# One column of the first layer: which engine sums slots 2 and 3, with new places for its sum, one load and one cast

## The edit

Slots 2 and 3 leave TensorE's list of pairs, so VectorE sums the column of slots 2, 3 and 4 where it did slot 4 alone. The column sum of phase 0 now lies in the tile of the hidden layer (not in use until slot 26) and that of phase 1 in a tile of its own, and the final sum of phase 0 is done ahead of slot 25 in place of slot 20. ScalarE issues the load of the column's weights ahead of two others, and makes the high part of the fifth piece of weights ahead of its first check of low bits, not behind it.

```diff
-PE_PAIRS = {3 * KS + 1: (0, 2), 15 * KS: (12,)}
+PE_PAIRS = {3 * KS + 1: (0,), 15 * KS: (12,)}
 PE_PSQ = {s + h for firsts in PE_PAIRS.values() for s in firsts for h in range(2)}
...
 PSQ_FIRST = 38
 LAST_CHECKS = 37
 LOW_SUM = 38
+PSQ_SUM = 25
 PE_FLAG = 36
...
         def tile_place(k):
             return k // KC * KC + KC - 1 - k % KC
+
+        psq_first = hidden0.rearrange("p i n -> p (i n)").rearrange("p (k n) -> p k n", n=WIDE)
         def acc_bank(phase, m, b):
...
             dve.wait_ge(mix_step[1], step + 3)
             nc.vector.tensor_scalar(halves, halves, 0.0, 1.0, ALU.max, ALU.min).then_inc(hidden0_ready[1], 1)
-        def dve_drain(dve, phase, drained):
+        def psq_sums(run):
+            return psq_first if run == 0 else psq_acc
+
+        def dve_drain(dve, phase, drained, run):
             b = PSQ_BANKS[phase]
-            acc = psq_acc[:, 0].rearrange("p (b n) -> p b n", n=COLS)
+            acc = psq_sums(run)[:, 0].rearrange("p (b n) -> p b n", n=COLS)
             nc.vector.tensor_tensor(acc, bank[:, b:b + BLKS, :], acc, ALU.add).then_inc(drained, 1)
         def dve_psq_sum(dve, phase, run):
-            nc.vector.tensor_tensor(psq_acc[:, 0], psq_acc[:, 0], psq_acc[:, 1], ALU.add).then_inc(psq_step[run], 1)
+            acc = psq_sums(run)
+            nc.vector.tensor_tensor(acc[:, 0], acc[:, 0], acc[:, 1], ALU.add).then_inc(psq_step[run], 1)
             dve.wait_ge(psq_step[run], 1)
-            sides = psq_acc[:, 0].rearrange("p (b c n) -> p b c n", c=2, n=BLOCK)
-            total = psq_acc[:, 1, 0:UNIT].rearrange("p (b n) -> p b n", n=BLOCK)
+            sides = acc[:, 0].rearrange("p (b c n) -> p b c n", c=2, n=BLOCK)
+            total = acc[:, 1, 0:UNIT].rearrange("p (b n) -> p b n", n=BLOCK)
             nc.vector.scalar_tensor_tensor(total, sides[:, :, 0, :], psq_bias[:, 0:1], sides[:, :, 1, :],
                                            ALU.add, ALU.add).then_inc(psq_step[run], 1)
             dve.wait_ge(psq_step[run], 2)
             nc.vector.scalar_tensor_tensor(psq[:, :], side[:, phase * UNIT:(phase + 1) * UNIT], 0.5,
-                                           psq_acc[:, 1, 0:UNIT], ALU.subtract, ALU.mult).then_inc(psq_ready[run], 1)
+                                           acc[:, 1, 0:UNIT], ALU.subtract, ALU.mult).then_inc(psq_ready[run], 1)
         def dve_hidden1(dve, run):
...
                 act.wait_ge(slab_landed if part == 0 else w_first_landed[part - 1], 16)
                 nc.scalar.copy(w_hi[:, FIRST_TILES[part]], first_raw(part)).then_inc(hi_first_ready, 1)
+            act.dma_start(con[:, C_WP:C_ALL], wp).then_inc(wp_landed, 16)
             act.dma_start(x_raw[:, 0, 0, COLS:WIDE], head_part(head, "block")).then_inc(x_block_landed[0], 16)
             act.dma_start(first_raw(1), head_part(head, "w1")).then_inc(w_first_landed[0], 16)
-            act.dma_start(con[:, C_WP:C_ALL], wp).then_inc(wp_landed, 16)
-            for part in range(4):
+            for part in range(len(FIRST_TILES)):
                 first_hi_part(part)
             for s in range(1, SLOTS):
                 for m in range(MT):
...
                     hi_part((s + 1) // CH_SLOTS)
                 if s % 2 == 1 and s < PER:
                     check_low_bits(s // 2)
-                if s == 1:
-                    first_hi_part(4)
             act.wait_ge(flag_ready, 1)
             general = act.value_load(flag[0:1, 0:1], min_val=0, max_val=1)
...
                 first = s in FIRST_PSQ
                 for kk in range(KS):
                     before = KS * psq_before(s) + kk
-                    acc, weight = psq_acc[:, kk], con[:, C_WP + s % PER * KS + kk:C_WP + s % PER * KS + kk + 1]
+                    acc, weight = psq_sums(s // PER)[:, kk], con[:, C_WP + s % PER * KS + kk:C_WP + s % PER * KS + kk + 1]
                     if before >= KS:
                         dve.wait_ge(psq_added, before - KS + 1)
                     if first:
...
                     set_up_psq()
                 if t == 3 * KS:
                     first_lo_part(4).then_inc(lo_ready, 1)
-            wait_landed(dve, FIRST - 1)
-            add_psq(FIRST - 1)
+            for s in range(2, FIRST):
+                wait_landed(dve, s)
+                add_psq(s)
             for s in range(FIRST, SLOTS):
                 if FIRST < s < PER and s % CH_SLOTS == 0:
...
                 if s == DVE_DRAIN:
                     dve.wait_ge(psq_taken, PAIRS)
                     dve.wait_ge(psq_added, KS * psq_before(s) - 1)
-                    dve_drain(dve, 0, psq_drained)
+                    dve_drain(dve, 0, psq_drained, 0)
                     dve.wait_ge(psq_drained, 1)
-                if s == PER:
+                if s == PSQ_SUM:
                     dve.wait_ge(side_landed, 16)
-                    dve.wait_ge(psq_added, KS * psq_before(s))
+                    dve.wait_ge(psq_added, KS * psq_before(PER))
                     dve.wait_ge(con_landed, 16)
                     nc.vector.tensor_scalar(psq_bias[:, :], con[:, C_BP:C_BP + 1], 2.0, None,
                                             ALU.mult).then_inc(psq_bias_ready, 1)
                     dve.wait_ge(psq_bias_ready, 1)
                     dve_psq_sum(dve, 0, 0)
+                    dve.wait_ge(psq_ready[0], 1)
                 if s == LOW_SUM:
                     dve.wait_ge(low_checked, SLOTS // 2)
                     nc.vector.reduce_sum(low_sum[:, :], low_sums[:, :], AXIS_X).then_inc(low_sum_ready, 1)
...
                     if s == DVE_MIX[m]:
                         dve.wait_ge(main_done, PER)
                         dve_mix(dve, 0, m, 0, BLKS, 0, m)
-                if s == PER:
-                    dve.wait_ge(psq_ready[0], 1)
                 if s not in PE_PSQ:
                     wait_landed(dve, s)
                     add_psq(s)
```

More of the change, by code:

```diff
@@ L705, in _ @@
                     dve.wait_ge(g_zeroed, (2 * MT + BLKS + 1) * (phase + 1))
-                    dve_drain(dve, phase, g_drained)
+                    dve_drain(dve, phase, g_drained, 2)
                     dve.wait_ge(g_drained, phase + 1)
```

## The computation

```python
wp = wfts @ ft_w.T + ft_b            # 1024 x 257
bp = bfts @ ft_w.T + ft_b
w, wpsqt = (wp[:, :256], wp[:, 256:])
b, bpsqt = (bp[:, :256], bp[:, 256:])
acc = stm * concat([w, b]) + (1 - stm) * concat([b, w])
x = crelu(acc)                       # 1024 x 512
x = crelu(x @ l1_w.T + l1_b)         # 1024 x 32
x = crelu(x @ l2_w.T + l2_b)
x = x @ l3_w.T + l3_b
return x + (wpsqt + bpsqt) * (stm - 0.5)
```

## Where the time went without the edit

| | |
|---|---|
| time, median of 3 (lowest, highest) | 164.3 us (164.06, 165.08) |
| the profiled execution: its time, its span | 163.81 us, 162.0 us |
| TensorE (PE) busy | 157.6 us, 97% of the span |
| VectorE (DVE) busy | 143.6 us, 89% |
| ScalarE (ACT) busy | 120.7 us, 75% |
| granted TensorE clock, mean | 0.997 |
| column sums by VectorE (L602) | 64 operations, 78.0 us |
| casts of whole slots by VectorE (L590) | 16, 19.5 us |

### Its profile

The page is one execution under the profiler, slowest core; times in us unless marked ns, Lnnn a source line. Parts: engine busy times, 40 slices in busy tenths (PEclk is TensorE's granted clock), DMA queues, the critical chain, the costliest instruction groups (busy, mean ns, idle before and its releaser), DMA issues.

```text
span 162.0 us, 2111 instructions
## 1 busy us (share of the span) xinstructions
PE 157.6 (97%) x797; PEld 125.1 (77%) x797; DVE 143.6 (89%) x160; ACT 120.7 (75%) x76; POOL 1.7 (1%) x9
## 2 busy tenths in 40 slices
PE   8799999999999999999999999999999999999993
PEld 2577688888888886888888888888888888788871
DVE  0559596999994999999999999999999999979992
ACT  3337698999999996989999999999595995400000
POOL 4000000000000000000000000000000000000000
PEclk9999999999999999999999999999999999999998
DMA  4999999999999996999999998799098800000000
GB/s 163 387 413 410 418 415 414 428 420 419 420 420 410 410 424 235 415 425 423 388 403 427 405 398 305 259 328 421 32 344 324 368 4 0 2 0 4 0 4 1
DMA packets 8955, 48.12 MB, mean 297 GB/s; under 512 B 1128, under 2 KB 1392, under 8 KB 4464
## 3 DMA queue, kind: packets, MB, share of 16 engines
q1 hardware_dynamic: 8504, 47.56, 73.5%
q10 hardware_dynamic: 440, 0.42, 0.8%
HBM read 47.97 MB, written 0.00 MB: 296 GB/s over the span
## 4 chain that ended last, share of the span: by engine, by line
DVE 33%; issue 18%; PE 1%; DVEq 0%
DVE psq_acc L602 12%; DVE x_cast L590 7%; DVE hidden L342 2%; DVE diff L338 2%; DVE black L339 2%; DVE psq_acc L354 2%; DVE hidden L344 1%; DVE psq_acc L358 1%; DVE diff L307 1%; DVE diff L311 1%; DVE hidden L313 1%; DVE hidden L315 1%; DVE psq L361 0%; DVE psq_acc L600 0%; PE bank L414 0%
## 5 line engine op out<-in xcount | busy, mean ns | idle before, releaser
L738 PE MATMUL bank<-x_cast,w_hi 128*128 128x512 f32 x320 | 100.2, 391 | 1.1 <-DVE x_cast L632 1.0
L738 PE MATMUL bank<-x_cast,w_lo 128*128 128x512 f32 x320 | 99.6, 389 | 0.0
L602 DVE SCALAR_TENSOR_TENSOR psq_acc<-raw,con,psq_acc 128x1024 f32<-128x1024 f32 x64 | 78.0, 1279 | 0.2 <-DMA raw<-x 0.2
L528 ACT ACTIVATE shared<-raw 128x4096 uint8<-128x4096 uint16 x20 | 72.3, 3617 | 0.2
L738 PEld LDWEIGHTS bank<-x_cast,w_hi 128*128 128x128 f32 x320 | 59.6, 188 | 15.6 <-issue 2.1
L738 PEld LDWEIGHTS bank<-x_cast,w_lo 128*128 128x128 f32 x320 | 60.1, 188 | 12.7
L535 ACT CAST x_cast<-raw 128x2048 fp32r<-128x2048 f32 x19 | 36.2, 1908 | 9.6 <-PE bank L738 6.8
L590 DVE CAST x_cast<-raw 128x2048 fp32r<-128x2048 f32 x16 | 19.5, 1221 | 0.8 <-DMA raw<-x 0.8
L582 DVE TENSOR_TENSOR w_lo<-raw,w_hi 128x1024 fp32r<-128x1024 f32 x8 | 9.8, 1221 | 4.9 <-ACT w_hi L519 4.9
L632 DVE CAST x_cast<-raw 128x1024 fp32r<-128x1024 f32 (+1 forms) x13 | 7.1, 567 | 7.7 <-DMA raw<-head 7.6
L574 ACT ACTIVATE shared<-bank,con 128x128 f32<-128x128 f32 x1 | 0.4, 367 | 17.7 <-PE bank L434 17.7
(11 more groups left out here) (54 smaller groups left out, 37.0 us busy)
## 6 DMA issues: line engine op xcount, KB each, us to landing
raw<-x SPq DMA_DIRECT2D x35, 1024.0 KB, 8.0
raw<-head SPq DMA_DIRECT2D x8, 512.0 KB, 8.6
raw<-w SPq DMA_DIRECT2D x8, 512.0 KB, 8.9
raw<-head SPq DMA_DIRECT2D x5, 256.0 KB, 5.2
side<-stm SPq DMA_DIRECT2D x1, 512.0 KB, 8.3
raw<-head SPq DMA_DIRECT2D x1, 384.0 KB, 3.9
raw<-head ACTq DMA_DIRECT2D x1, 256.0 KB, 4.1
con<-consts SPq DMA_DIRECT2D x1, 229.0 KB, 7.9
```

What stands on the lines that cost most here:

```text
L528: nc.scalar.activation(low_bits[:, :, :], words.rearrange("p k (n h) -> p k n h", h=2)[:, :, :, 0], ACT.Copy, accum_out=low_sums[:, pair:p ...
L602: done = nc.vector.scalar_tensor_tensor(acc, x_raw[:, s % RING, kk], weight, acc, ALU.mult, ALU.add)
L738: return nc.tensor.matmul(bank[:, acc_bank(s // PER, m, b), :], (w_hi, w_lo)[part][:, tile_place(k), m * P:(m + 1) * P], x_cast[:, s % CAS ...
```

## Timing with the edit

Run time went up by 3.1%.

| | before | after |
|---|---|---|
| time, median of 4 runs each (lowest, highest) | 164.69 us (164.06, 165.28) | 169.07 us (168.67, 170.35) |
| the profiled execution: its time, its span | 163.81 us, 162.0 us | 169.36 us, 167.6 us |
| granted TensorE clock, mean | 0.997 | 0.987 |
| TensorE, VectorE, ScalarE busy | 157.6, 143.6, 120.7 us | 159.9, 148.2, 121.0 us |

The kernel became slower: ratio 1.0313, 95% interval 1.0285 to 1.0342, which on 164.69 us is 4.7 to 5.6 us. The granted clock is the share of its full speed at which TensorE was let run.

The account below looks back on a forecast made before the run. The prediction took TensorE as the bound where the change acts, with VectorE feeding it with nothing to spare. It summed 164.3 + 2.9 (late slot 6, saved 0.5 counted) - 0.1 (end) = 167.1 us, range 166.0 to 168.8.

Parts of the forecast that it names:

- The direction: Whole kernel: slower by over 1%, chance 0.87; within 1% 0.10, faster by over 1% 0.03.
- the wait: TensorE ahead of slot 6: stands still about 3.4 us, begins near 32.1 instead of 29.24, 2.9 us late.
- VectorE's chain from 21.13 us: VectorE ahead of slot 6: multiplications and sums to 29.7, low part and cast to about 32.1; four added sums cost 4.8 us.
- no second wait follows: After slot 6: VectorE takes about 7.1 us for two slots with weights, TensorE 7.3, so no second stall.
- The clock: TensorE behind slot 6: products run without a wait for data to the last; no term for a slower clock.
- The start: Earlier load of the column's weights touches only the start; TensorE's delay vanishes in the stall, VectorE reaches 21.13 as before.
- The end and the moved sum: Kernel's end: VectorE loses less than TensorE, some 0.1 us gained; moving the final sum from slot 20 to 25 removes no work.
- the forecast gain of 0.1 us: At the end: VectorE's later idle time (2.07 us ahead of one low part) absorbs delay, bringing some 0.1 us.
- The way to the other side: VectorE reaches the column sums far earlier than 21.13, stall stays near 0.6 us: 164.1 us; no separate chance given.
- the idle time that could take up work: VectorE ahead of slot 6: idle time of 1.12, 0.17 and 0.20, with overlaps, absorbs about 1.7 us of the sums.

## Review

### Why the prediction was wrong

The direction and the wait held. A clock that falls with the wait was not in the sum, nor was a delay of VectorE at the start, and so the size did not hold: 167.1 us was forecast, with a range up to 168.8, and 169.07 was measured, 4.4 to 5.6 us above the kernel before in place of 2.8.

**The main cause.** TensorE takes the inputs slot by slot, 256 features each, and needs VectorE's cast of slot 6 before it can begin that slot. In the kernel before, VectorE ended this cast with 0.26 us to spare; the change puts four column sums (parts of the layer's 257th output) of 1.2 us each into VectorE's program ahead of it. TensorE stands still for 3.2 us, and this wait makes its clock fall to half for the work that follows. With these sums left to no engine, and the load of the column's weights put back, the kernel took 164.18 us in place of 168.52: the sums, with the wait and the clock that they bring, are nearly the whole loss. With all sums in, the load put back, and TensorE's idle time filled by 13 products of constants, it took 167.0 us, 2.85 us above the kernel before: that is the wait, less the pair of column products that TensorE no longer does. Without the products of constants it took 168.52: some 1.5 us are the clock.

**The wait: right.** The prediction added up VectorE's chain from 21.13 us (two multiplications, six sums, low part, cast) to 32.1 us and had TensorE begin slot 6 2.9 us late. With the load of the column's weights put back to its old place, slot 6 began at 32.00, 2.76 us late, after a wait of 3.19 us (3.4 forecast). That it isn't won back, and that no second wait follows, held too: in the changed kernel the last product is as late at the end (160.21 against 154.64, 5.57 us) as the sixth group of two products of slot 6 was (5.55 us).

**The clock: the step that failed.** The prediction took TensorE's products behind the wait at their pace of before, two in 0.62 us, and gave no reason. In the changed kernel they took 1.06 us, at a granted clock of 0.50 from 34 to 37 us, after the engine had been idle from 29.9 to 33.15; that lost 1.64 us in the trace. With the load put back, slot 6 began at 32.00 without and at 32.10 with products in the idle time, and these kept the clock at 1.00 and gave back 1.5 us (168.52 to 167.0). In the changed kernel they gave back 1.8 us (169.07 to 167.28), of which a part may be an earlier landing at the start. No later wait took up the loss, so it went to the end unhidden. The Trainium skill, page "TensorE: Matmul & The Clock Gate", section "HAM oscillation — how this bites in real kernels", tells of waits for data behind which the products begin at the low clock; the trace of the kernel with the load put back agrees, with 0.50 from the first product on after a wait of 3.19 us.

**The start: a smaller step that failed.** The prediction said that the earlier load of the column's weights touches only the start, and that a delay of TensorE there vanishes in the wait. The second half is true, but the delay was also VectorE's, and VectorE's chain is what the wait is made of. The second piece of weights landed at 7.87 us in place of 5.89, VectorE's low part of it came later, and the column sums began at 22.15 in place of 21.13: 1.02 us in the trace. By the medians it is less, 0.55 us (169.07 against 168.52 with the load put back), and 0.3 us between the two kernels with filled idle time (167.28 against 167.0). In the trace of the former of these two the piece landed at 6.97 us, and the sums began at 21.34 against 21.10, so the delay is not the same in every execution. In the kernel before the same edit made no difference to the median (164.23 against 164.07 us, ratio 0.9989 to 1.0025), although in its one trace TensorE came to the column's products 0.84 us later; why is not shown. The share of the start, 0.3 to 1.0 us, isn't settled better than that.

**The end and the moved sum: no size.** The last mix began 0.43 us behind the last product, against 0.45 before, so the forecast gain of 0.1 us was at most 0.02. (The prediction put the last product near 154.9; its row runs from 154.64 to 155.03, which changes no term.) With the column sums of slots 2 and 3 left out and the load put back, what remains of the change, the saved pair, the moved final sum, its new tile and the earlier piece of weights, made no measurable difference together (ratio 0.997 to 1.0014).

**The way to the other side**, a time near that of the kernel before, was that VectorE would reach the sums far earlier than 21.13; in every trace of a kernel with the four sums it reached them at 21.00 or later.

### What to carry to other kernels

Before moving work to an engine that is "89% busy", look at what it must deliver next and how long ahead of its use: here the slack was 0.26 us, and the idle time that could take up work (about 1.7 us) was smaller than the work (4.8 us); with two sums more ahead of the cast in place of four (the other two done by no engine), and the load put back, the loss was 0.4 us in place of 4.4. When a forecast contains a wait on TensorE like this one of 3.2 us, price the products behind it at the low clock too (1.4 to 1.6 us here), or fill the wait. And follow a delay at the start on every engine it reaches, not only on the one that bounds the kernel before, since the change may have made another one the bound.

### What the hardware showed that was not expected

A load of 20 KB issued first on ScalarE's queue moved landings on both queues: SyncE's first load, from 4.72 us to 3.89 (3.71 in the kernel before with only this edit), and the second piece of weights, from 5.89 to 7.87 (7.75; 6.97 in an execution of the changed kernel with products in the wait). That loads issued by different engines share the same DMA engines and interleave is stated by the Trainium skill, page "DMA: Bandwidth & Descriptors", section "Issuing engines are not separate DMA queues"; these landings agree.

At the start, the first products ran at half pace in some executions and not in others: with the load put back and the column of slots 2 and 3 summed by no engine, two products took 1.06 us up to 9.7, in the kernel before 0.62 us from the second group on, and the granted clock reads 1.00 from 7 to 9 us in both. Rows of the former:

```profile
7.19 1.06 PE L744 MATMUL bank<-x_cast,w_hi 128*128 128x512 f32 x2
...
7.00:9.00 2.00, 2.00 (x6) 1.54 (x6) 0.57 (x3) 0.62 (x1) 0.00 (x0) 1.00 1.02 415
```

So a column of the granted clock near the start should be read beside the length of the products. It may be part of why single runs of one kernel differ by up to 1.5 us (163.64 to 165.16); that wasn't tried.
